# Eight-core attention and expert kernel: expert sums all on one engine, attention sums gathered in smaller steps, last layer reordered

## The diff under test

VectorE adds both samples of experts 2 to 14 and, later, sample 1 of the last three; the scaling on ScalarE and the sum on GpSimd are gone, and the experts' outputs rotate through three banks instead of two. The query biases and the warming products are put in another order. A gather of four steps is done in two halves, by key block, after two different steps; the last gather is done head by head. The sums of sample 1's last two tiles go to bank 4, and its unfolding copies come behind all exponentials. GpSimd scales the last ternary weights one unit earlier. In the last layer all four relus of sample 1 are on ScalarE, one power of sample 0 on VectorE, `second4` of sample 0 is cut in two around the turn of sample 1 and around the turned pieces, the roundings come ahead of the sums of squares, and the sum of powers is made from half as many blocks after one more addition on GpSimd. Declarations of the tiles and semaphores that go are left out of the diff.

```diff
@@ -98,20 +98,19 @@
 }
 TERNARY_LATE = {19: ("above", 1), 23: ("ternary", 1)}
 T_AT = {step: n + 1 for n, step in enumerate([step for steps in TERNARY.values() for step in steps] + list(TERNARY_LATE.values()))}
-OUT_BANK = (4, 5)
+OUT_BANK = (4, 5, 6)
 SHARED_AFTER = 4
-HELPED = tuple(range(4, NE - 1))
 FIRST_ONLY = 3
-HELPED_BANK = 6
 
 ADDS = []
-for _expert in range(SH, NE):
-    ADDS += [(_expert, b) for b in range(1 if _expert in HELPED else B)]
+for _expert in range(SH, NE - FIRST_ONLY):
+    ADDS += [(_expert, b) for b in range(B)]
     if _expert == SHARED_AFTER:
         ADDS += [("shared", b) for b in range(B)]
-ADDS.insert(len(ADDS) - 1, ("helped", 1))
+ADDS += [(_expert, b) for b in range(B) for _expert in range(NE - FIRST_ONLY, NE)]
 
 SUM_BANK = 2
+LAST_BANK = 4
 MAX_BANK = (4, 5, 6)
 MAX_TURN_BANK = 7
 SCORE_BANK = (0, 1, 3)
@@ -123,13 +122,13 @@
 
 
 LEAD = 9
-SCALED_AT = (1, 2, 6, 7)
+SCALED_AT = (1, 2, 5, 6)
 PERM = (0, 2, 1, 3)
 TURN_AFTER = 2
 QUERIES = ((0, (0,)), (0, (1,)), (0, (2, 3)), (1, (0, 1)), (1, (2, 3)))
 QUERY_BANK = (0, 1, 7, 3, 2)
 QUERIES_KEPT = (1, 2, 3)
-WARM_BANK = 5
+WARM_BANK = 3
 QUERIES_BEFORE = {8: 4}
 
 
@@ -148,9 +147,11 @@
 N0 = 2
 
 
-def out_bank(j):
-
-    return 7 if j < SH or j == NE - 1 else OUT_BANK[j % 2]
+def out_bank(j, b=0):
+
+    if j >= NE - FIRST_ONLY and b:
+        j -= 1
+    return 7 if j < SH or j == NE - 1 else OUT_BANK[(j - SH) % 3]
 
 
 def expert(j):
...
...
@@ -366,6 +365,10 @@
 
         eng.wait_ge(weighed, max(n for n, (what, _) in enumerate(ADDS) if what == j) + 1)
 
+    def weighed_before(eng, j, b):
+
+        eng.wait_ge(weighed, ADDS.index((j, b)) + 1)
+
     def key_part(c):
 
         return kz[:, c // 2, 2 * (c % 2):2 * (c % 2) + 2, :].bitcast(F32).rearrange("p i t -> p (i t)")
@@ -380,6 +383,8 @@
     def query_kept(n):
 
         return (qkf[:, 0:L] if n == 1 else rest[:, n - 2, :]).rearrange("p (i l) -> p i l", l=L)
+
+    sums_last = bank[:, LAST_BANK, 0:L]
 
     def blocks_at(n):
 
@@ -516,16 +521,6 @@
                 pool.wait_ge(xn_ok, B + b + 1)
                 nc.gpsimd.tensor_tensor(x_all[:, b, :], x_all[:, b, :], xn[:, b, :], ALU.add).then_inc(xn_added, 1)
 
-            def add_scaled(n):
-
-                pool.wait_ge(out_scaled, n + 1)
-                if n == 0:
-                    ins = nc.gpsimd.tensor_copy(x_helped[:, :], scaled_out[:, 0, :])
-                else:
-                    pool.wait_ge(helped, n)
-                    ins = nc.gpsimd.tensor_tensor(x_helped[:, :], x_helped[:, :], scaled_out[:, n % 2, :], ALU.add)
-                ins.then_inc(helped, 1)
-
             def scale_ternary(n):
 
                 m, half = n // 2, slice(NW // 2 * (n % 2), NW // 2 * (n % 2) + NW // 2)
@@ -535,11 +530,6 @@
 
             for j in range(WS + 2, NE):
                 weights_low(j)
-                if j - 5 in HELPED:
-                    add_scaled(HELPED.index(j - 5))
-            for n, j in enumerate(HELPED):
-                if j + 5 >= NE:
-                    add_scaled(n)
 
             def query(n):
 
@@ -591,6 +581,8 @@
                 hidden_rest(n)
             pool.wait_ge(h2_ok, N0)
             nc.gpsimd.tensor_tensor(h_4[:, 0:HID // 2], h_4[:, 0:HID // 2], h_4[:, HID // 2:HID], ALU.add).then_inc(h4_added, 1)
+            pool.wait_ge(h4_added, 1)
+            nc.gpsimd.tensor_tensor(h_4[:, 0:HID // 4], h_4[:, 0:HID // 4], h_4[:, HID // 4:HID // 2], ALU.add).then_inc(h4_added, 1)
             pool.wait_ge(powers_ok, 1)
             nc.gpsimd.tensor_scalar(power_of[:, 2:3], power_of[:, 0:1], 1.0 / HID, 2.0 ** -23, ALU.mult, ALU.add).then_inc(power_added, 1)
 
@@ -689,24 +681,12 @@
             weights_high(2 + WS - 1)
             gelu(3)
             weights_high(3 + WS - 1)
-            def scale_outputs(j):
-
-                n = HELPED.index(j)
-                act.wait_ge(used, j + 1)
-                act.wait_ge(route, ROUTE_STEPS)
-                if n >= 2:
-                    act.wait_ge(helped, n - 1)
-                nc.scalar.activation(scaled_out[:, n % 2, :], bank[:, HELPED_BANK, 0:L], ACT.Copy,
-                                     scale=cw[:, 1, CT + expert(j):CT + expert(j) + 1]).then_inc(out_scaled, 1)
-
             for j in range(SH, NE):
                 if j == NE - 2:
                     act.wait_ge(table_ok, 3)
                     nc.scalar.activation(table[:, :], epsc[:, :], ACT.Sqrt, bias=epsc[:, :]).then_inc(table_ok, 1)
                 if j == NE - 1:
                     norm_root(act, 2, 0)
-                if j - 1 in HELPED:
-                    scale_outputs(j - 1)
                 if j + 2 < NE:
                     gelu(j + 2)
                 if j + 1 + WS < NE:
@@ -747,6 +727,15 @@
                 act.wait_ge(m_turned, u + 1)
                 nc.scalar.copy(qt[:, i, L * b:L * b + L], bank[:, MAX_TURN_BANK if u else SCORE_BANK[0], 0:L]).then_inc(q_shifted, 1)
 
+            def unfold(b):
+
+                act.wait_ge(gathered2, TILES * b + 2)
+                act.wait_ge(half_ok, 2)
+                for n in (1, 2, 3):
+                    act.wait_ge(q_ok[n], 1)
+                nc.scalar.activation(swap_in[:, b, :], bank[:, SUM_BANK, 0:L], ACT.Identity, scale=half1[:, :]).then_inc(att_step, 1)
+                nc.scalar.activation(val[:, b, :], bank[:, SUM_BANK, 0:L], ACT.Identity, scale=half0[:, :]).then_inc(att_step, 1)
+
             shift(0)
             query_high(4)
             for g in range(NS):
@@ -756,16 +745,8 @@
                 nc.scalar.activation(probs[:, g % (2 * RING), :], bank[:, SCORE_BANK[g % 3], :], ACT.Exp).then_inc(probed, 1)
                 if g % GROUPS == 2 and g + 2 < NS:
                     shift(g // GROUPS + 1)
-                u = g // GROUPS
-                if g % GROUPS == 3 and u % TILES == 2:
-                    b = u // TILES
-                    act.wait_ge(gathered2, u)
-                    act.wait_ge(half_ok, 2)
-                    for n in (1, 3):
-                        act.wait_ge(q_ok[n], 1)
-                    act.wait_ge(q_ok[2], 1)
-                    nc.scalar.activation(swap_in[:, b, :], bank[:, SUM_BANK, 0:L], ACT.Identity, scale=half1[:, :]).then_inc(att_step, 1)
-                    nc.scalar.activation(val[:, b, :], bank[:, SUM_BANK, 0:L], ACT.Identity, scale=half0[:, :]).then_inc(att_step, 1)
+                if g == 3 * GROUPS - 1:
+                    unfold(0)
                 if g == H + 3:
                     act.wait_ge(gathered2, TILES)
                     nc.scalar.copy(sums0[:, :], bank[:, SUM_BANK, L:2 * L]).then_inc(sums_out, 1)
@@ -811,30 +792,28 @@
                     total, bias = power_of[:, 1:2], power_of[:, 2:3]
                 nc.scalar.activation(rms[:, 0, b:b + 1], total, ACT.Sqrt, scale=1.0 / HID, bias=bias[:, 0:1]).then_inc(rms_ok, 1)
 
+            unfold(1)
             split_high(0)
             nc.scalar.copy(x_kept[:, :, :], turned_at(7, 0)).then_inc(x4_kept, 1)
+            act.wait_ge(gathered2, NU)
+            act.wait_ge(folded, FOLDED + FOLD_PIECES)
+            nc.scalar.activation(last_val[:, :], sums_last, ACT.Identity, scale=half1[:, :]).then_inc(att_step, 1)
             act.wait_ge(table_ok, 5)
             nc.scalar.activation(table[:, :], epsc[:, :], ACT.Sqrt, bias=epsc[:, :]).then_inc(table_ok, 1)
-            act.wait_ge(gathered2, NU)
-            act.wait_ge(folded, FOLDED + FOLD_PIECES)
-            nc.scalar.activation(last_val[:, :], bank[:, SUM_BANK, L:2 * L], ACT.Identity, scale=half1[:, :]).then_inc(att_step, 1)
             relu(0)
             square(0, h_high, hs_high)
             square(0, h_ok, h_sq)
             relu(1)
+            norm_root(act, 3, 1)
             square(1, h_high, hs_high)
-            norm_root(act, 3, 1)
             square(1, h_ok, h_sq)
+            split_high(1)
             power(0)
-            split_high(1)
-            power(1)
-            relu_piece(0)
-            relu_piece(1)
-            round_high(0)
-            round_high(1)
+            for n in range(HP):
+                relu_piece(n)
+            for n in range(HP):
+                round_high(n)
             sum_half(0)
-            round_high(2)
-            round_high(3)
             mean_power(0)
             sum_half(1)
             mean_power(1)
@@ -971,7 +950,7 @@
                     if j == SH:
                         dve.wait_ge(xn_added, b + 1)
                     weighed_wait(dve, j, b)
-                    nc.vector.scalar_tensor_tensor(out=x_all[:, b, :], in0=bank[:, out_bank(j), L * b:L * b + L],
+                    nc.vector.scalar_tensor_tensor(out=x_all[:, b, :], in0=bank[:, out_bank(j, b), L * b:L * b + L],
                                                    scalar=cw[:, b, CT + expert(j):CT + expert(j) + 1], in1=x_all[:, b, :],
                                                    op0=ALU.mult, op1=ALU.add).then_inc(weighed, 1)
 
@@ -981,12 +960,6 @@
                 for b in range(B):
```

(153 more changed lines are left out.)

## The computation

```python
x = x + _L0_xattn_ref(ctx, ctx, _layernorm(x), ssm_kernel, D, 8)      # long convolution, 16 heads
x = x + _L0_ffn_ref(_layernorm(x), wa, ...)                            # 16 routed experts, 2 shared
x = x + _L1_xattn_ref(_layernorm(x), ctx, mask, mask, Wq, bq, Wk, bk, Wv, bv)
x = x + _L1_ffn_ref(_layernorm(x), W_fc, W_proj)                       # x: [16, 128, 256] float32

def _L0_ffn_ref(x, ...):                 # every expert for every token
    topk_p, topk_i = top_k(sigmoid(x @ wa), 2);  topk_p /= sum(topk_p)
    combine = sum(one_hot(topk_i, 16) * topk_p)
    expert = (gelu(x @ g[e] + gb[e]) * (x @ w1[e] + b1[e])) @ w2[e] + b2[e]
    return x + sum(shared experts) + sum_e(combine[..., e] * expert_e)

def _L1_xattn_ref(target, source, ...):  # 16 heads of 8 channels, 256 x 256 each
    amap = softmax(mask * (q.T @ k) / sqrt(8) - (1 - mask) * 1e6) * mask
    return amap @ v

def _L1_ffn_ref(x, W_fc, W_proj):        # both weights made ternary in groups of 64
    h = square(relu(x @ ternary(W_fc).T))                              # 1024 wide
    return (h * rsqrt(mean(h * h) + eps)) @ ternary(W_proj).T
```

## Where the time went without the edit

| what | value |
|---|---|
| time, median of 3 runs | 143.78 us (143.33 to 143.99) |
| profiled execution, its own time | 143.67 us |
| span of its slowest core | 142.0 us (the eight: 139.5 to 142.0) |
| granted TensorE clock, by core | 0.998 to 1.0 |
| busy TensorE, VectorE, ScalarE, GpSimd | 128.5, 97.2, 96.7, 77.1 us |
| chain that ended last | TensorE 65%, issue 9%, DMA 8%, VectorE 7%, ScalarE 7% |

### One profiled run, no edit

How to read it: one execution, slowest core, us unless ns; L and a number is a source line. 1 busy time by engine, 2 the same in 40 slices (tenths; PEclk the granted TensorE clock), 3 DMA queues, 4 the chain that set the end, 5 groups by cost and what they waited for, 6 DMA issues and landing times.

```text
span 142.0 us, 3627 instructions; the slowest of 8 cores (139.5 to 142.0 us)
## 1 busy us (share of the span) xinstructions
PE 128.5 (90%) x983; PEld 102.1 (72%) x986; DVE 97.2 (68%) x214; ACT 96.7 (68%) x190; POOL 77.1 (54%) x99
## 2 busy tenths in 40 slices
PE   5995999997999999989989978998999998796992
PEld 3683765753979889879879946867787865484891
DVE  5099883864563558877588786879699797176383
ACT  5513484969697979678675652965668687879470
POOL 6069959604548948876885522277701375264500
PEclk9999999999999999999999999999999999999999
DMA  2999999478006334568501500000000000000002
GB/s 42 246 251 337 320 306 207 149 235 355 9 5 215 107 120 129 205 180 213 202 3 40 112 0 2 0 5 0 0 2 5 0 5 2 0 0 2 5 2 74
DMA packets 5620, 14.54 MB, mean 102 GB/s; under 512 B 844, under 2 KB 1118, under 8 KB 5345
## 3 DMA queue, kind: packets, MB, share of 16 engines
q1 hardware_dynamic: 5457, 14.04, 33.2%
q10 hardware_dynamic: 144, 0.26, 0.7%
HBM read 12.99 MB, written 0.26 MB: 93 GB/s over the span
## 4 chain that ended last, share of the span: by engine, by line
PE 65%; issue 9%; DMA 8%; DVE 7%; ACT 7%; POOL 1%; ACTq 1%; DVEq 0%; POOLq 0%; SPq 0%
PE bank L1320 14%; PE bank L1364 10%; PE bank L1460 6%; PE bank L1512 6%; PE bank L1493 5%; DMA ctx_t<-in_ctx_t 4%; PE bank L1210 4%; DMA w_raw<-in_experts 4%; PE bank L1573 3%; PE bank L1208 2%; PE bank L1243 2%; PE bank L1442 2%; DVE front L353 2%; ACT scaled_out L699 2%; PE bank L1476 1%
## 5 line engine op out<-in xcount | busy, mean ns | idle before, releaser
L495 POOL TENSOR_TENSOR w_low<-w_raw,w_high 128x512 fp32r<-128x512 f32 x18 | 24.0, 1342 | 6.1 <-ACT w_high L603 5.9
L1320 PE MATMUL bank<-x_high,w_high 128*128 128x256 f32 x72 | 23.1, 321 | 0.0
L756 ACT ACTIVATE work<-bank 128x512 f32<-128x512 f32 x32 | 17.4, 605 | 8.3 <-PE bank L1493 7.9
L1091 DVE TENSOR_REDUCE mx<-bank 128x2 f32<-128x512 f32 x32 | 20.0, 683 | 3.4 <-PE bank L1460 3.4
L1364 PE MATMUL bank<-w_raw,y 128*128 128x256 f32 x72 | 18.8, 385 | 1.9 <-ACT scaled_out L699 1.8
L1320 PE MATMUL bank<-x_high,w_low 128*128 128x256 f32 x72 | 20.3, 282 | 0.0
L1320 PE MATMUL bank<-x_low,w_high 128*128 128x256 f32 x72 | 20.3, 282 | 0.0
L1364 PEld LDWEIGHTS bank<-w_raw,y 128*128 128x128 f32 x72 | 12.2, 189 | 4.3 <-issue 3.2
L1320 PEld LDWEIGHTS bank<-x_high,w_high 128*128 128x128 f32 x72 | 13.7, 190 | 2.3 <-issue 1.2
L1460 PE MATMUL bank<-kz,w_low 128*128 128x256 f32 x64 | 13.4, 301 | 1.4 <-DVE w_low L1070 0.6
L526 POOL TENSOR_TENSOR x_helped<-x_helped,scaled_out 128x256 f32<-128x256 f32 x12 | 9.9, 823 | 8.6 <-ACT scaled_out L699 8.5
(11 more groups left out here) (218 smaller groups left out, 306.2 us busy)
## 6 DMA issues: line engine op xcount, KB each, us to landing
w_raw<-in_experts SPq DMA_DIRECT2D x18, 384.0 KB, 4.3
front<-in_toeplitz SPq DMA_DIRECT2D x8, 256.0 KB, 7.7
front<-in_w_fc SPq DMA_DIRECT2D x1, 1024.0 KB, 6.3
front<-in_w_proj SPq DMA_DIRECT2D x1, 1024.0 KB, 9.5
kz<-work SPq DMA_DIRECT2D x8, 128.0 KB, 3.0
wqkv<-in_wqkv_t SPq DMA_DIRECT2D x1, 576.0 KB, 9.6
x_all<-in_x ACTq DMA_DIRECT2D x1, 256.0 KB, 5.9
ctx_t<-in_ctx_t SPq DMA_DIRECT2D x1, 256.0 KB, 5.7
```

The costliest lines, as they stand in the source:

```text
L495: nc.gpsimd.tensor_tensor(w_low[:, s, :], w_raw[:, j % WR, 0:WU], w_high[:, s, :].bitcast(F32), ALU.subtract).then_inc(w_low_ok, 1)
L756: nc.scalar.activation(probs[:, g % (2 * RING), :], bank[:, SCORE_BANK[g % 3], :], ACT.Exp).then_inc(probed, 1)
L1091: nc.vector.tensor_reduce(mx[:, g // GROUPS, :, g % GROUPS], bank[:, MAX_BANK[g % 3], :].rearrange("p (k s) -> p k s", k=KB), AX_X, ALU.ma ...
L1320: mm = nc.tensor.matmul(o, w[:, j % WS, c], xs[:, k, :], start=(k == 0 and n == 0), stop=(k == KB - 1 and n == 2))
```

## A guess before measuring

The prediction took TensorE as the expert stage's limit (7.61 of 8 us) and three places as setting the end. It summed 143.78 - 0.4 - 2.0 - 0.5 = 140.9 us, range 139.6 to 142.3 us in 8 of 10 cases.

## On the chip

New time over old: 1.0168, so slower.

The changed kernel took 146.28 us (median of four runs, 145.92 to 146.34) against 143.83 us for the kernel before on the same chip. The ratio is 1.0168 with a 95% interval of 1.0132 to 1.0204: slower by 1.7%.

A forecast was written before the change was run, and what follows sets the result against it.

The forecast's parts named there:

- The three gains of the forecast: Savings at the joint of experts and attention, the attention's last steps and sample 1's last layer: 0.4, 2.0 and 0.5 us.
- Joint: Between experts and attention: VectorE loses 1.22 us of waiting and adding, gains two weighings of 0.48 us; 0.4 us gained.
- The strongest rival that was named: Near the expert stage's end VectorE takes 1.5 us more, passes 8 us: 144.6 us; slower by over 0.5% had chance 0.03.
- Attention's end: Attention's last steps: ScalarE's waits and copies go, the last gather shrinks, sample 0's turn limits this; 2.0 us gained.
- The waits and copies that ScalarE was to lose: At the attention's end: waits of 0.86 and 0.34 us behind whole gathers, two unfolding copies of about 0.48 us; 2.2 us.
- the 0.74 us wait of sample 0's chain: At the attention's end: GpSimd's late ternary scaling cost 0.74 us; without it sample 0's norm comes that much earlier.
- Last layer: Sample 1's last layer: a 0.53 us rounding wait, relus all on ScalarE, half the power products gone; 0.5 us gained.

## Review

### Why the prediction was wrong

The forecast was 140.9 us, faster by 2%; measured were 146.28 us, slower by 1.7%. The main cause is TensorE's clock, for which the forecast had no term: it fell to half at the start of the attention, and with it kept the time was 143.57 us. The three gains of the forecast came out wrong too, the first too small and the other two too large or of the wrong sign.

**The main cause, missed: a gap at the joint drops the clock.** The forecast treated the joint between experts and attention as a question of VectorE's time only. In fact the freed joint left TensorE standing still for 1.33 us between its last warming product and the first query projection, where the kernel before had late products, biases and four pairs of warming products behind three waits; the change keeps two pairs, without a wait ahead of them, and they are done 1.33 us early. Some 2 us later the granted clock fell to 0.50 on the slowest core and stayed there for about 7 us; its way from the first to the last maxima reduction took 29.09 us, against 26.70 us on a core that kept its clock. Six of eight cores lost clock in the profiled execution, and the slowest core sets the time. With six more pairs of warming products in the gap, and nothing else altered, every clock of the profiled execution stayed at 0.996 or more and the time fell from 146.28 to 143.57 us, by 2.7 us. That is nearly the whole loss: the kernel before took 143.24 us beside it (143.83 us beside the changed kernel), so 0.3 us of loss remain. The gap was there on all cores, also on the two that kept their clock; what decides between them no run here shows. The Trainium skill, in TensorE: Matmul & The Clock Gate, "What's actually happening", says that a gate sets the array's clock by how busy the engine has been recently, with a half rate of 1.2 GHz beside the full 2.4 GHz. The windows at 0.50 and 1.00 agree.

**Joint: the forecast gain of 0.4 us was too small.** It was the difference of a wait and an addition saved (1.22 us) and two weighings moved. It put at nothing that ScalarE's scaling had held TensorE: the waits for it were 0.39, 0.17, 0.39 us in the expert stage and 0.83 us ahead of the last expert products (slowest core), and the idle time ahead of the second expert products went from 1.9 to 0.2 us. With the clock kept, the attention began 1.6 us earlier (median over the cores, 88.1 to 86.4 us; 86.2 to 86.7 us in four kernels alike up to there).

**The strongest rival that was named did not happen.** VectorE was to be overfilled by more weighings, 1.5 us near the stage's end. There are 13 more in all, 11 in the stage and 2 at the joint (the forecast counted 13 for the stage beside the two); near the stage's end its busy time went from 6.80 to 7.21 of 8 us on the cores compared, and it handed over earlier.

**Attention's end: 2.0 us were forecast, 0.63 us came, and 0.57 us were lost in the loop.** The waits and copies that ScalarE was to lose, 2.2 us, gave 1.5: from the last reduction to the last exponential it took 7.97 us before and 6.47 us after (core 0). The failing step lies behind: the last gather, 1.07 us for four heads in 16 instructions, was to shrink to a quarter for one head. The last head alone took 1.05 us in 4 instructions, and behind the turn of sample 0 it ended 2.06 us after the last exponential, where the whole gather had ended after 1.20 us. Products of different heads go to different columns of the array and overlap, with starts 0.007 us apart; the four of one head start 0.22 to 0.24 us apart, so a gather of one head is as long as one of four. The Trainium skill, in TensorEngine Tiling (Array Packing), "Key Properties", says that tiles operate independently and in parallel; the two durations agree. The other failing step was to take the halved gather as free. A unit of four steps grew from 3.52 us (four of them from 100.93 to 115.03 us on core 0 before) to 3.69 us (98.04 to 112.81 us on core 0 after); the likely reason, argued and not tested by itself, is that the array goes to narrow tiles and back twice instead of once. The same section says that a change of mode drains TensorE, and the trace agrees in so far as two full products behind a gather show 0.50 us where two others show 0.40 us. Made whole again inside the loop, the gathers gave back 0.74 us there and cost 0.86 us at the end, and the time stayed the same, 146.25 us (with the clock loss still in it). GpSimd's earlier ternary scaling did remove most of the 0.74 us wait of sample 0's chain, but that chain still took 6.95 us from the last reduction to its norm, 7.17 us before; a new pause of 0.46 us ahead of the mean took most of it, and its cause stays open.

**Last layer: 0.5 us gain were forecast, 1.2 us loss came.** With clocks kept in both, putting the old last layer back lowered the time from 143.57 to 142.41 us (on two chips, where the kernel before took 143.24 and 143.35 us; 1.30 us by the stages). The forecast had seen only the 0.53 us wait for a rounding that stood behind a sum of squares, which became 0.39 us, and half of the power products, which went from 0.95 to 0.50 us. It missed two things. First, one power moved to VectorE made GpSimd's addition start later, 1.02 us behind the first half product of sample 1 instead of 0.30 us, and a second addition follow, both across VectorE's squares of sample 1 (GpSimd after, core 0):

```profile
130.77 1.28 POOL L583 TENSOR_TENSOR front<-front 128x512 f32<-128x512 f32 x1 [1.07 <-DVE front L1126]
132.20 0.72 POOL L585 TENSOR_TENSOR front<-front 128x256 f32<-128x256 f32 x1
```

The four squares then ran from 131.5 us on with up to 0.94 us each, 0.41 us before; without the additions they took 0.42 us. TensorE waits for them, as the turned pieces now follow the half products directly, where eight second products stood between before (TensorE after, core 0, and the same place before, core 1, without a wait):

```profile
132.49 0.41 PE L1570 MATMUL bank<-ident,work 128*128 128x128 f32 x2 [0.62 <-DVE work L1131]
133.35 0.41 PE L1570 MATMUL bank<-ident,work 128*128 128x128 f32 x2 [0.46 <-DVE work L1131]
```

```profile
133.53 0.60 PE L1600 MATMUL bank<-ident,work 128*128 128x128 f32 x4
```

The Trainium skill, in SBUF — State Buffer, "Who interferes with whom", says that a VectorE instruction with two SBUF inputs and a GpSimd instruction that reads SBUF share a port under an exclusive lock. Squares and additions are of that kind, and the durations with and without the additions agree. Second, the sum of powers now stands among TensorE's last products, and root, sum of squares and second root follow it in order on ScalarE (core 0 after):

```profile
136.65 0.26 ACT L793 ACTIVATE rms<-bank,epsf 128x1 f32<-128x1 f32 x1 [0.71 <-PE bank L1550]
136.81 0.62 ACT L779 ACTIVATE front<-work 128x512 f32<-128x512 f32 x1
...
137.67 0.29 ACT L793 ACTIVATE rms<-power_of 128x1 f32<-128x1 f32 x1
```

From TensorE's last product to the last output it is 1.27 us (137.61 to 138.88), against 0.58 us before (139.24 to 139.82). Removing the additions alone did not help, 143.96 us: it cut TensorE's waits for the squares from 1.08 to 0.23 us, but the sums on TensorE, then of eight blocks instead of two, took 1.34 us more ahead of this same chain. The traces split what the new order costs from the first half product on, 1.75 us on these cores: TensorE's last product ends 1.06 us later (7.86 against 6.80 us), about the length of the two waits, and the chain behind it takes 0.69 us more. No run takes the order of the turned pieces or the place of the sums by itself, so how much each would give back is not tested.

**The account with the clock kept.** Against the kernel before: 1.6 us earlier at the start, 0.6 us later in the loop, 0.6 us earlier at the last gather, 0.1 us later up to the half products, 1.7 us later at the end, together 0.1 us slower (0.11 us unrounded); measured 143.57 against 143.24 us. In the measured outcome, slowest core against slowest core, the start is 1.9 us earlier (89.5 to 87.7 us), the loop 3.05 us longer (26.04 to 29.09 us), the last gather 0.6 us earlier, the half products 0.1 us later and the end 1.7 us later: 2.4 us slower, with the loop at the lowered clock as the largest term. The change without its gap and without its new last layer is faster than the kernel before, 0.9913 of its time (0.9862 to 0.9963). By the stages this gain is the joint's: the attention began 1.4 us earlier, and what follows up to the last output took 0.5 us longer than before.

### What to carry to other kernels

When a handover gets faster, ask what TensorE does in the time set free: with warming products there it kept the clock, left open it cost 2.7 us here. Cutting a packed gather by head does not shorten its last piece, since the heads are what overlaps; and a cheap operation moved to "idle" GpSimd time is to be placed against what VectorE reads at that moment. Where a sum feeds a chain of roots on the way to the output, its place among TensorE's products sets the end and should be chosen as carefully as theirs.

### What was not expected of the hardware

- One stop of 1.33 us behind a stage that was busy for 43.8 of 44 us was followed, on six of eight cores, by a half clock, for about 7 us on the slowest core, beginning some 2 us after the stop had ended, with TensorE busy again.
- A gather of one head in 4 instructions took 1.05 us, one of four heads in 16 instructions 1.07 us.
- Sums of powers with one output column took 0.50 us for 4 instructions and 1.84 us for 16, about as much per instruction as a product with 256 columns (0.11 and 0.12 us from start to start).
